# Attention steps written out, output projection as three high/low products, routing's first half moved by one step

### What does this kernel compute?

```python
x = x + jnp.tanh(g_xattn[0]) * _L0_xattn_ref(_layernorm(x), ctx_1024, W_qkv, W_proj, b_proj)
x = x + jnp.tanh(g_ffn[0]) * _L0_ffn_ref(_layernorm(x), router_w, w1, b1, w2, b2)
x = x + jnp.tanh(g_xattn[1]) * _L1_xattn_ref(_layernorm(x), ctx_1024, ctx_1024, wq, wk, wv, wo)
x = x + jnp.tanh(g_ffn[1]) * _L1_ffn_ref(_layernorm(x), gate_W, gate_b, W1, b1, g1, be1, W2, b2, g2, be2)
# both attentions: softmax(q k^T / 4) v per head, then the output projection (@ W_proj or @ wo.T)
# _L0_ffn_ref: the top expert of 8 for each token, its place in the expert by a cumulative sum over tokens
...
logits = x_flat @ router_w.T
chosen_e = jnp.argmax(probs, axis=-1)
pos = jnp.take_along_axis(jnp.cumsum(onehot, axis=0), chosen_e[:, None], axis=1)[:, 0] - 1.0
kept = pos < C
```

### Which lines change?

Four things are done together. All engines' attention steps of both stages are written out instead of looped. The output projection becomes three fp32r products for each of the two pieces: ScalarE writes a rounded copy `o_hi` beside `o_t`, GpSimd subtracts for `o_lo`, and the weights are split into `wp_hi` and `wp_lo` once for each stage; its six matmuls come after the transposes of `xh` and no longer ahead of them. `w_p` shares one tile with `w_v` and is loaded after `w_v` has been split; `xh`, `x_t` and `o_n` have one buffer instead of two. In the routing, VectorE's first half (top expert and one-hot rows) is issued at `b = s - 9`, at the end of the step before the one in which TensorE counts; on GpSimd, `c_lo` comes after the two masked products.

```diff
-        w_v = sb("w_v", [P, C, D])
+        w_vp = sb("w_vp", [P, C, D])
-        w_p = sb("w_p", [P, C, D])
+        wp_hi = sb("wp_hi", [P, C, D], F32R)
+        wp_lo = sb("wp_lo", [P, C, D], F32R)
-        xh = psb("xh", [P, 2, D])
-        x_t = psb("x_t", [P, 2, C, P])
+        xh = psb("xh", [P, D])
+        x_t = psb("x_t", [P, C, P])
-        o_n = psb("o_n", [P, 2, H, DH])
+        o_n = psb("o_n", [P, H, DH])
+        o_hi = psb("o_hi", [P, 2, C, P], F32R)
+        o_lo = psb("o_lo", [P, 2, C, P], F32R)
...
 # SyncE
+                    if s.known and s.off == -1:
+                        sp.wait_ge(s_wv[n], 2)
+                        sp.dma_start(w_vp[:], wp[n]).then_inc(s_w[n], 16)
...
 # GpSimd: ahead of the masked products km_r and qm; c_lo (b = s - 1) moves behind them
+                    b = s - 4
+                    if b.within(B):
+                        pool.wait_ge(y["o_t_done"].of(b), y["o_t_done"].at(b))
                         if (b - 2).begun:
+                            pool.wait_ge(y["pr_done"].of(b - 2), y["pr_done"].at(b - 2))
+                        nc.gpsimd.tensor_tensor(o_lo[:, b.parity], o_t[:, b.parity], o_hi[:, b.parity], ALU.subtract)\
+                            .then_inc(y["o_lo_done"].sem, 1)
...
 # ScalarE
                         nc.scalar.activation(o_t[:, b.parity].rearrange("p a k -> p (a k)"), b4[:, 0:D], ACT.Copy).then_inc(y["o_t_done"].sem, 1)
+                        nc.scalar.activation(o_hi[:, b.parity].rearrange("p a k -> p (a k)"), b4[:, 0:D], ACT.Copy).then_inc(y["o_t_done"].sem, 1)
...
+                    if s.known and s.off == 1:
+                        act.wait_ge(s_w[n], 64)
+                        nc.scalar.activation(w_vp[:], w_vp[:], ACT.Copy, scale=g_t[:, n:n + 1]).then_inc(s_wp[n], 1)
+                        act.wait_ge(s_wp[n], 1)
+                        nc.scalar.activation(wp_hi[:], w_vp[:], ACT.Copy).then_inc(s_wp[n], 1)
...
 # TensorE, behind the transposes of xh (b = s + 1)
                     b = s - 4
                     if b.within(B):
-                        pe.wait_ge(y["o_t_done"].of(b), y["o_t_done"].at(b))
+                        pe.wait_ge(y["o_lo_done"].of(b), y["o_lo_done"].at(b))
...
                         for c in range(C):
-                            mm = pe.matmul(b6[:, 0:D], o_t[:, b.parity, c, :], w_p[:, c, :], start=(c == 0), stop=(c == C - 1))
+                            for ot, w in ((o_hi, wp_hi), (o_hi, wp_lo), (o_lo, wp_hi)):
+                                mm = pe.matmul(b6[:, 0:D], ot[:, b.parity, c, :], w[:, c, :],
+                                               start=(c == 0 and ot is o_hi and w is wp_hi), stop=(c == C - 1 and ot is o_lo))
                         mm.then_inc(y["pr_done"].sem, 1)
...
 # VectorE: top, diff, firsts, first, onehot
-                    b = s - 10      # ahead of the statistics, o_n and x1 of the step
+                    b = s - 9       # behind x1 and its statistics, at the end of the step
                     if n == 0 and b.off % CH == 0 and b.within(B):
...
+                    if s.known and s.off == 2:
+                        dve.wait_ge(s_wp[n], 2)
+                        nc.vector.tensor_tensor(wp_lo[:], w_vp[:], wp_hi[:], ALU.subtract).then_inc(s_wp[n], 1)
...
 # every engine (TensorE had SPAN if n else None)
-                run_steps(eng, B, LEAD, TAIL[n], WARM, step, SPAN)
+                run_steps(eng, B, LEAD, TAIL[n], WARM, step, None)
```

More of the change, by code:

```diff
@@ L380, in flamingo_gated @@
                  km_done=1, qm_done=1, v_done=1, v_out=1, s1_done=1, max_done=1, max_turned=1, nmax_done=1, s2_done=1, exp_done=1,
-                 av_done=1, o_pad_done=1, o1_done=1, o_norm=2, o2_done=1, o_t_done=1, pr_done=1, res_biased=1, x1_done=1,
+                 av_done=1, o_pad_done=1, o1_done=1, o_norm=2, o2_done=1, o_t_done=2, o_lo_done=1, pr_done=1, res_biased=1, x1_done=1,
                  n2_stats=2, n2_rstd=2, xh2_done=1, x2_turned=1, x2_t_done=1, lg_done=1, lg_read=1, top_steps=5, ex_done=1,
@@ L464, in attention_weights @@
             def attention_weights(n):
-                for dst, src in ((w_q, wq), (w_k, wk), (w_v, wv), (w_p, wp)):
+                for dst, src in ((w_q, wq), (w_k, wk), (w_vp, wv)):
                     sp.dma_start(dst[:], src[n]).then_inc(s_w[n], 16)
@@ L517, in step @@
                         fstep(At(0, s.off - F_AFTER))
-                run_steps(sp, B, LEAD, TAIL[n], WARM, step, SPAN)
+                    if s.known and s.off == -1:
+                        sp.wait_ge(s_wv[n], 2)
+                        sp.dma_start(w_vp[:], wp[n]).then_inc(s_w[n], 16)
+                run_steps(sp, B, LEAD, TAIL[n], WARM, step, None)
                 for b in range(B - 4, B):
@@ L679, in step @@
                             .then_inc(y["res_biased"].sem, 1)
-                    b = s - 1
+                    b = s - 4
                     if b.within(B):
-                        pool.wait_ge(y["c_hi_done"].of(b), y["c_hi_done"].at(b))
+                        pool.wait_ge(y["o_t_done"].of(b), y["o_t_done"].at(b))
                         if (b - 2).begun:
-                            pool.wait_ge(y["v_done"].of(b - 2), y["v_done"].at(b - 2))
-                        nc.gpsimd.tensor_tensor(c_lo[:, b.parity], c_t[:, b.off % 4], c_hi[:, b.parity], ALU.subtract)\
-                            .then_inc(y["c_lo_done"].sem, 1)
+                            pool.wait_ge(y["pr_done"].of(b - 2), y["pr_done"].at(b - 2))
+                        nc.gpsimd.tensor_tensor(o_lo[:, b.parity], o_t[:, b.parity], o_hi[:, b.parity], ALU.subtract)\
+                            .then_inc(y["o_lo_done"].sem, 1)
                     b = s
@@ L695, in step @@
                         masked(qm[:, b.parity], qk[:, b.off % 4, 0:2, :]).then_inc(y["qm_done"].sem, 1)
+                    b = s - 1
+                    if b.within(B):
+                        pool.wait_ge(y["c_hi_done"].of(b), y["c_hi_done"].at(b))
+                        if (b - 2).begun:
+                            pool.wait_ge(y["v_done"].of(b - 2), y["v_done"].at(b - 2))
+                        nc.gpsimd.tensor_tensor(c_lo[:, b.parity], c_t[:, b.off % 4], c_hi[:, b.parity], ALU.subtract)\
+                            .then_inc(y["c_lo_done"].sem, 1)
                     b = s - 12
@@ L709, in step @@
                         fstep(At(0, s.off - F_AFTER))
-                run_steps(pool, B, LEAD, TAIL[n], WARM, step, SPAN)
+                run_steps(pool, B, LEAD, TAIL[n], WARM, step, None)
                 if n == 0:
@@ L773, in _ @@
                 y = sy[n]
-                act.wait_ge(s_w[n], 64)
-                nc.scalar.activation(w_p[:], w_p[:], ACT.Copy, scale=g_t[:, n:n + 1]).then_inc(s_wp[n], 1)
-                nc.scalar.activation(wv_hi[:], w_v[:], ACT.Copy).then_inc(s_wv[n], 1)
+                act.wait_ge(s_w[n], 48)
+                nc.scalar.activation(wv_hi[:], w_vp[:], ACT.Copy).then_inc(s_wv[n], 1)
                 def step(s):
@@ L788, in step @@
                         act.wait_ge(y["x_turned"].of(b), y["x_turned"].at(b))
-                        if (b - 2).begun:
-                            act.wait_ge(y["qk_done"].of(b - 2), y["qk_done"].at(b - 2))
-                        nc.scalar.activation(x_t[:, b.parity].rearrange("p a k -> p (a k)"), b7[:, P:P + D], ACT.Copy)\
+                        if (b - 1).begun:
+                            act.wait_ge(y["qk_done"].of(b - 1), y["qk_done"].at(b - 1))
+                        nc.scalar.activation(x_t[:].rearrange("p a k -> p (a k)"), b7[:, P:P + D], ACT.Copy)\
                             .then_inc(y["x_t_done"].sem, 1)
@@ L796, in step @@
                         if (b - 2).begun:
+                            act.wait_ge(y["o_lo_done"].of(b - 2), y["o_lo_done"].at(b - 2))
+                        if (b - 2).begun:
                             act.wait_ge(y["pr_done"].of(b - 2), y["pr_done"].at(b - 2))
                         nc.scalar.activation(o_t[:, b.parity].rearrange("p a k -> p (a k)"), b4[:, 0:D], ACT.Copy).then_inc(y["o_t_done"].sem, 1)
+                        nc.scalar.activation(o_hi[:, b.parity].rearrange("p a k -> p (a k)"), b4[:, 0:D], ACT.Copy).then_inc(y["o_t_done"].sem, 1)
                     b = s - 3
@@ L865, in step @@
                         fstep(At(0, s.off - F_AFTER))
-                run_steps(act, B, LEAD, TAIL[n], WARM, step, SPAN)
+                    if s.known and s.off == 1:
[3 more added lines that the diff above has]
+                        nc.scalar.activation(wp_hi[:], w_vp[:], ACT.Copy).then_inc(s_wp[n], 1)
+                run_steps(act, B, LEAD, TAIL[n], WARM, step, None)
                 if n == 0:
@@ L997, in _ @@
                 y = sy[n]
-                pe.wait_ge(s_w[n], 64)
-                pe.wait_ge(s_wp[n], 1)
+                pe.wait_ge(s_w[n], 48)
                 pe.wait_ge(s_wv[n], 2)
@@ L1043, in step @@
                             mm = pe.transpose(b4[:, c * P:(c + 1) * P],
```

(70 more changed lines are left out.)

### What does the profiler show before the change?

One profiled execution on the slowest core, in us unless ns is written; L12 is line 12 of the kernel. 1 busy time (PEld: TensorE's weight loads), 2 busy tenths in 40 slices (PEclk: granted clock), 3 DMA queues, 4 the chain that ended last, 5 costly groups with the idle time before them and its releaser, 6 DMA issues.

```text
span 2315.0 us, 55192 instructions
## 1 busy us (share of the span) xinstructions
PE 2190.0 (95%) x18512; PEld 1811.2 (78%) x18512; DVE 1749.1 (76%) x4736; ACT 1193.1 (52%) x2397; POOL 1230.9 (53%) x2200
## 2 busy tenths in 40 slices
PE   6999999999699999999969999999989999999997
PEld 5878778777588888888858888888777777777775
DVE  5888888887465665666569887788678888888885
ACT  4655555555233333233236666666566666666663
POOL 5667667676200000000057666666468888888886
PEclk9999999999799999999989999999999999999998
DMA  7412121211221222221042222222100000000000
GB/s 233 143 58 65 56 65 57 63 59 49 103 94 40 91 84 85 86 83 55 28 135 66 75 69 68 73 66 71 49 26 29 28 28 27 27 27 27 27 24 17
DMA packets 125389, 148.06 MB, mean 64 GB/s; under 512 B 13835, under 2 KB 117523, under 8 KB 122773
## 3 DMA queue, kind: packets, MB, share of 16 engines
q1 hardware_dynamic: 119060, 128.84, 17.4%
q0 software_dynamic: 6144, 16.79, 2.3%
HBM read 86.86 MB, written 58.72 MB: 63 GB/s over the span
## 4 chain that ended last, share of the span: by engine, by line
PE 71%; DVE 11%; POOL 8%; issue 5%; ACT 2%; DMA 1%; POOLq 0%; SPq 0%; DVEq 0%; ACTq 0%
PE ps L1201 11%; PE ps L1074 10%; PE ps L1215 8%; PE ps L1059 5%; PE ps L1139 5%; PE ps L1217 4%; PE ps L1013 4%; PE ps L1158 4%; PE ps L972 4%; DVE u2g L1275 3%; PE ps L925 3%; PE ps L1106 3%; PE ps L1030 2%; DVE h_st L1244 2%; PE ps L1007 2%
## 5 line engine op out<-in xcount | busy, mean ns | idle before, releaser
L1344 DVE TENSOR_REDUCE nmax<-ps 128x16 f32<-128x2048 f32 x128 | 293.0, 2289 | 51.4 <-PE ps L1030 51.4
L665 POOL COPY slot_in<-slot_all 128x1 int32 (+1 forms) x64 | 18.2, 284 | 566.9 <-DMA eo_d<-eo 566.9
L896 ACT ACTIVATE hid<-ps,b_in 128x512 f32<-128x512 f32 x192 | 132.4, 690 | 361.0 <-PE ps L1201 338.4
L834 ACT ACTIVATE prob_t<-ps 128x2048 f32<-128x2048 f32 x128 | 240.5, 1879 | 76.6 <-PE ps L1013 76.6
L1215 PE MATMUL ps<-w_hl,hid_hi 128*128 128x512 f32 x768 | 269.6, 394 | 0.0
L1201 PE MATMUL ps<-xgt_hi,w_hl 128*128 128x512 f32 x768 | 242.9, 392 | 1.5 <-DVE xgt_lo L1543 1.5
L972 PE MATMUL ps<-w2f,a_t 128*128 128x256 f32 x1024 | 243.3, 381 | 0.0
L972 PEld LDWEIGHTS ps<-w2f,a_t 128*128 128x128 f32 x1024 | 195.5, 191 | 27.4
L1217 PE MATMUL ps<-w_hl,hid_lo 128*128 128x256 f32 x768 | 214.9, 280 | 0.0
L748 ACT ACTIVATE z<-ps,h_rs 128x256 f32<-128x256 f32 x256 | 123.7, 563 | 164.6 <-POOL h_rs L620 164.6
L639 POOL TENSOR_TENSOR km_r<-qk,cst 128x512 fp32r<-128x512 f32 x128 | 133.4, 1042 | 119.1 <-ACT qk L824 118.8
(11 more groups left out here) (201 smaller groups left out, 6030.5 us busy)
## 6 DMA issues: line engine op xcount, KB each, us to landing
c_t<-in_ctx_in_dram SPq DMA_DIRECT2D x128, 128.0 KB
w_raw<-in_w_dram SPq DMA_DIRECT2D x16, 1024.0 KB, 8.0
x_d<-x SPq DMA_DIRECT2D x128, 128.0 KB, 2.1
slots_d<-zeros SPq DMA_DIRECT2D x12, 1024.0 KB, 5.9
xg<-slots_d SPq DMA_DIRECT2D x24, 512.0 KB, 4.7
eo_d<-eo SPq DMA_DIRECT2D x24, 512.0 KB, 3.3
x_in<-in_x_dram SPq DMA_DIRECT2D x64, 128.0 KB, 2.1
x_in<-x_d SPq DMA_DIRECT2D x64, 128.0 KB, 2.3
```

The costliest lines, as they stand in the source:

```text
L834: nc.scalar.activation(prob_t[:].rearrange("p a k -> p (a k)"), scores.rearrange("p a k -> p (a k)"), ACT.Exp, scale=SOFT).then_inc(y["exp ...
L896: nc.scalar.activation(hid[:, fc % 2, :], ps[:, 4 + fc % 2, 0:G], ACT.Gelu, bias=b1_in[:, e.parity, fc:fc + 1]).then_inc(z["hid_done"].sem, 1)
L1344: nc.vector.tensor_reduce(nmax[:, b.parity, :, 0:4], scores.rearrange("p a (r k) -> p a r k", k=P), AX_X, ALU.max, negate=True).then_inc(y ...
```

### How long did it take before?

| | |
|---|---|
| median of 3 launches | 2317.06 us (2315.38 to 2320.44) |
| the profiled execution | 2316.81 us, span 2315.0 us |
| busy over the span | PE 95%, DVE 76%, POOL 53%, ACT 52% |
| first attention, 120 to 560 us: busy | PE 420.64, DVE 379.15, POOL 305.67, ACT 248.81 us of 440 |
| second attention, 1260 to 1690 us: busy | PE 423.50, DVE 336.68, POOL 275.29, ACT 262.90 us of 430 |
| chain that ended last | PE 71%, DVE 11%, POOL 8%, issue 5% |
| mean granted clock of TensorE | 0.983 |

### What was predicted before the run?

TensorE was taken to bound both attention stages. Projection 27, routing move 16, written-out loops 2 and later weight load 1 summed to 46 us, giving 2271 us, range 2250 to 2294 us.

### Did it help?

Faster: a run takes 1.6% less time than it did.

The kernel after took 2281.16 us (median of 4 launches, 2280.37 to 2282.22) against 2317.36 us before; the ratio is 0.9842, with a 95% interval of 0.9829 to 0.9854. That is 36.2 us faster, against a forecast of 46 us.

A forecast was written before the change was run, and what follows sets the result against it.

The forecast's parts named there:

- The first half ahead of the maximum reduction may bring a new wait of up to 1.4 us; 16 us counted of 22.: First attention's routing: moving VectorE's first half sooner ends TensorE's waits for one-hot rows, about 22 us, 16 counted.
- The feared new wait: First attention's routing: the moved 2.6 us delay the maximum reduction, which has 1.2 us of room; TensorE waits up to 1.4 us.
- Three products in place of each float32 one remove 0.27 and 0.16 us from each step, 27 us.: Output projection, both attentions: six matmuls take the V projection's 0.70 us instead of 0.97 and 0.86, over 64 steps each.
- The copy and the subtraction fall on engines that have room.: Output projection's added work on ScalarE and GpSimd: wanted only at the step's end, with no cost counted.
- the forecast 10 us: Second attention's share of the 27 us projection term: 0.16 us in each of 64 steps.
- Writing the loops out gives perhaps 2 us.: Attention loops of both stages: perhaps 2 us, since the chain shows nothing at the loop's edges.
- The later load of the output weights gives about 1 us.: Loading of the output weights: doing it later was counted as about 1 us of gain.
- The strongest way to a slower kernel: Both attentions: TensorE stalls some 0.5 us in 128 steps, 64 us against 27 gained, 2354 us; chance of slower 0.04.

### Why was the prediction right in its total and wrong in its terms?

The kernel became 36.2 us faster (2317.36 to 2281.16 us), inside the forecast range of 2250 to 2294 us, and the forecast named 46 us of gain. The main cause of the gain is the move of the routing's first half: done alone in the kernel before it brought 29.0 us (2288.98 us against 2317.97 us beside it), and with everything else of the change but not the move the kernel took 2314.15 us, nearly as before. The prediction gave the move 16 us and the projection 27 us; they were worth 29 to 33 and 8.6 us. That the sum still came near is luck: the two errors cancelled for the most part. What each part is worth depends on the others, so the measured parts do not add up to 36.2 us. "The first attention" and "the second" below are the times between the first and the last maximum reduction of the stage: 544.4 and 476.7 us before, 513.7 and 474.3 us after.

**The first half ahead of the maximum reduction may bring a new wait of up to 1.4 us; 16 us counted of 22.** The mechanism of the gain was right (TensorE no longer waits for the one-hot rows, 18.2 us in 13 chunks before), the size was too small, for two reasons.

- The feared new wait did not come: TensorE waited 0.9 us in all for the reduction between 120 and 560 us. The reduction had 1.2 us of room, and the first half shrank from 2.6 to 0.97 us, because its small operations no longer ran beside GpSimd's masked products: `diff` fell from 0.80 to 0.20 us, `firsts` from 0.96 to 0.21 us. GpSimd and VectorE in the kernel before:

```profile
303.21 1.04 POOL L639 TENSOR_TENSOR km_r<-qk,cst 128x512 fp32r<-128x512 f32 x1 [1.07 <-ACT qk L824]
304.21 1.04 POOL L639 TENSOR_TENSOR qm<-qk,cst 128x512 f32<-128x512 f32 x1
```

```profile
303.50 0.80 DVE L1398 TENSOR_TENSOR diff<-lg,top 128x32 f32<-128x32 f32 x1
304.34 0.96 DVE L1400 SCALAR_TENSOR_TENSOR firsts<-diff,cst 128x32 f32<-128x32 f32 x1
```

- The old wait cost more than itself. Behind some of these waits TensorE's clock fell, and the matmuls that followed ran longer. One of them in the kernel before, and the windows around it (us, PE busy, PEld busy, DVE, ACT, POOL, granted clock, DMA share, GB/s):

```profile
340.63 0.19 PE L1119 MATMUL ps<-onehot,tri 128*128 128x40 bf16 x1 [1.42 <-DVE onehot L1408]
```

```profile
339.00:341.00 2.00, 0.58 (x10) 0.38 (x8) 1.85 (x7) 1.81 (x2) 1.83 (x4) 1.00 0.00 0
341.00:342.00 1.00, 1.00 (x8) 0.92 (x8) 0.70 (x4) 0.00 (x0) 0.89 (x3) 1.00 0.07 29
342.00:345.00 3.00, 3.00 (x20) 2.47 (x18) 1.53 (x8) 0.66 (x2) 1.20 (x4) 0.53 0.27 78
345.00:346.00 1.00, 1.00 (x22) 0.66 (x24) 1.00 (x1) 0.39 (x1) 0.50 (x1) 0.71 0.80 219
```

TensorE was busy for 0.58 of 2.00 us around the wait that ended at 340.63 us, and about 1.5 us after that end its granted clock fell (mean 0.59 from 342 to 343 us); it was 0.50 in the single microseconds from 343 to 345, which is 1.2 of 2.4 GHz. Of the 14 routing steps between the first and the last reduction of the first attention five took 10.97 to 11.50 us, while the others took 9.95 to 10.24 us. Eight steps took 69.68 us without such a fall and 71.13 with one, so five falls cost about 5 x 1.45 = 7 us. With the move alone eight steps took mostly 66.2 to 66.5 us; that is about 1.6 us for each of 14 chunks, 23 us, and the 7 us of clock on top, together near the 29.1 us that the first attention lost (544.4 to 515.3 us). The falls come and go with the wait: between 120 and 540 us the clock fell four times in the kernel before, four times in the changed kernel without the move and three times in the kernel before with its loops written out, and never with the move, alone or in the changed kernel. But 13 waits of 1.36 to 1.42 us in the kernel before were followed by a fall only five times; why in these and not in the others stays open.

**Three products in place of each float32 one remove 0.27 and 0.16 us from each step, 27 us.** This step failed. With float32 alone put back the changed kernel took 2289.77 us, so the products are worth 8.6 us. In the first attention the 0.97 us of the old projection were partly a matter of its place behind the router's matmuls: behind the transposes of `xh` the same float32 matmuls took 0.87 us and the transposes 0.27 us instead of 0.22, so the arithmetic saves 0.16 us there as well, as in the second attention (0.86 to 0.71 us; the step 7.59 to 7.43 us). And it saves only where TensorE sets the pace. In the step in which VectorE turns counts into slots, VectorE sets it (9.36 us with float32, 9.37 with three products), and without the move the saved time turned into waits for VectorE altogether: the first attention then took 544.5 us, as before, with 21.5 us of waits for the one-hot rows against 18.2, and 6.4 us for `o_n`.

**The copy and the subtraction fall on engines that have room.** This step failed too. GpSimd had room in its load, but not in its order, and the place of `c_lo`, which the sum left out, cost most. With `c_lo` behind the masked products, GpSimd runs products in a row while VectorE has small work to do. The step of each chunk in which VectorE turns counts into slots (the slot work) took 9.37 us, and 9.36 us with the float32 projection and no subtraction at all, against 9.04 us with the move alone in the old order; TensorE waited 6.7 us for `o_n`. With `c_lo` alone put back ahead of the products that step took 8.89 us and the kernel 2273.3 us, 8 us less. In the second attention the subtraction has a part in it. Timelines of GpSimd and VectorE after, at a step of 9.08 us where others take 7.43:

```profile
1491.19 1.12 POOL L675 DMA_INDIRECT y_in<-eo_d,slot_in  x1 [2.25 <-issue]
1492.34 0.74 POOL L691 TENSOR_TENSOR o_lo<-o_t,o_hi 128x256 fp32r<-128x256 f32 x1
1493.02 1.05 POOL L645 TENSOR_TENSOR km_r<-qk,cst 128x512 fp32r<-128x512 f32 x1
1494.02 1.04 POOL L645 TENSOR_TENSOR qm<-qk,cst 128x512 f32<-128x512 f32 x1
1495.02 0.72 POOL L707 TENSOR_TENSOR c_lo<-c_t,c_hi 128x256 fp32r<-128x256 f32 x1
```

```profile
1492.50 3.54 DVE L1430 SCALAR_TENSOR_TENSOR rows<-y_in,wgt_all,x_in 128x256 f32<-128x256 f32 x1
```

One operation of VectorE stands for 3.54 us and ends 0.30 us after the last of GpSimd's four operations in a row (`o_lo`, `km_r`, `qm`, `c_lo`); its shortest of the 64 took 0.48 us. With `c_lo` ahead of the products the same operation started 0.7 us later in the row, took 2.85 us, and again ended 0.30 us after the row did. The Trainium skill, page "SBUF — State Buffer", section "Who interferes with whom", says that a VectorE instruction with two inputs in SBUF contends with a GpSimd instruction that reads SBUF, that the ports they share are an exclusive lock, and that the order of issue decides which of the two blocks. The trace agrees (`diff` 0.80 against 0.20 us; in the slot work `wgt_all` 0.70 us beside `c_lo` against 0.21 us without it), and here the block lasted, by the times above, through four GpSimd instructions, not one.

This is where the second attention's gain went. Its ordinary steps gained 0.155 us each, but two steps of 9.08 and 9.07 us and the early ones around 9.00 and 9.43 us gave most of it back, and of the forecast 10 us 2.4 were left. In the two early steps the same VectorE operation stood for 3.12 and 3.08 us. With the float32 projection, so without the copy and the subtraction, none of these long steps came up (7.25, 7.75 and 7.57 us in their places). The second step of the pair is long for another reason: TensorE had waited 1.56 us for `o_n`, and its granted clock was then 0.50 (same columns as above):

```profile
1496.00:1498.00 2.00, 0.62 (x10) 0.43 (x14) 1.90 (x7) 0.22 (x2) 0.92 (x3) 1.00 0.31 73
1498.00:1499.00 1.00, 1.00 (x32) 0.77 (x24) 1.00 (x1) 0.52 (x2) 0.34 (x1) 0.69 0.38 132
1499.00:1501.00 2.00, 2.00 (x14) 1.84 (x9) 1.70 (x2) 0.90 (x2) 1.51 (x2) 0.50 0.49 127
```

Without the move the same wait came (1.57 us), the clock did not fall, and that step took 7.46 us. The stop of 2.25 us of GpSimd ahead of the row has no releaser in the profile, and its cause stays open.

**Writing the loops out gives perhaps 2 us.** Alone it gave 1.4 to 2 us (2315.93 us), as forecast. But in the changed kernel it is a condition of the gain: with the loops back the kernel took 2310.12 us, 29 us more, 24 of them in the second attention. There TensorE stood twice at each of the four turns of the loop, for 1.30 to 2.80 us (2.08 and 1.95 us at the first), and then ran at half clock for some microseconds. The kernel before had no stop there; in each of the body's 8 steps its projection takes four matmuls in the trace, where the changed one takes six. The Trainium skill, page "Runtime: NRT & Kernel Launch", section "Instruction fetch mechanics", says that a taken branch whose target lies outside what the engine holds makes it fetch the target before it goes on. The instruction packets fit this in part: on queue q8 the changed kernel with loops fetched 16 from 1310 to 1420 us and 15 from 1420 to 1530 us, and the kernel before 4 and none. But written out, the changed kernel fetched 12 and 11 and did not stop, so fetching alone is not what stops TensorE. No run varied the length of the body alone, so the cause of the stop is argued and not shown.

**The later load of the output weights gives about 1 us.** The first maximum reduction came 1.7 us sooner (20.35 to 18.64 us), and with the move alone or the loops written out alone it did not (20.20 and 20.64 us). The load was not tried alone, so that it is the cause is not shown.

**The strongest way to a slower kernel: written-out streams, or the longer path to the projection, make TensorE stall by 0.5 us in each step.** It did not happen. The ordinary steps of the second attention became shorter (7.59 to 7.43 us), and the stalls came with the loops and not without them.

### What carries over to other kernels?

A wait that TensorE makes once every few steps can cost the wait and, now and then, a stretch at half clock behind it. Moving the producer to where the consumer has room was worth more here (29 us) than the sum of the waits (about 22 us), and more than shortening TensorE's own work, which gains nothing in steps that another engine paces. Before an operation is added to GpSimd or reordered there, look at which small VectorE operations will run beside it, and at how many GpSimd instructions stand in a row. A change that makes a loop's body longer has to be timed with the loop and written out, since the stop at the branch may come only with the longer body.

### What was unexpected in the hardware?

- At the loop's first turn TensorE stood for 2.08 and 1.95 us with a body of 8 steps of the changed kernel, and not at all with that of the kernel before; two steps then took 9.51 and 12.52 us instead of 7.43 each, 7.2 us more, and 6.0 to 6.5 us more at each of the other three turns.
- With four GpSimd instructions in a row, one VectorE operation took 3.54 us and ended only 0.30 us after the last of them.
- Thirteen waits of TensorE of nearly one length (1.36 to 1.42 us) were followed by a fall of its clock only five times.
- The same operation on 128 x 32 elements took 0.21 or 0.96 us, the longer time beside a masked product of GpSimd.
- Four float32 matmuls of the projection took 0.97 us behind the router's matmuls and 0.87 us behind the transposes of `xh`.
